# The gates' exponential in the first layer's experts, as a power of one half on GpSimd

### Which function is being tuned?

```python
def _L0_ffn_ref(x, W1, b1, W2, b2, Wg, bg):
    logits = jnp.einsum('bsd,de->bse', x, Wg) + bg
    probs = jax.nn.softmax(logits, axis=-1)
    top1 = jnp.argmax(probs, axis=-1)
    out = jnp.zeros_like(x)
    for e in range(E):                      # E = 8
        coef = jnp.where(top1 == e, probs[..., e], 0.0)[..., None]
        h = jax.nn.gelu(jnp.einsum('bsd,dh->bsh', x, W1[e]) + b1[e], approximate=False)
        y = jnp.einsum('bsh,hd->bsd', h, W2[e]) + b2[e]
        out = out + coef * y
    return out
...
x = x + _L0_ffn_ref(_layernorm(x, axis=-1), L0_ffn_W1, L0_ffn_b1, L0_ffn_W2, L0_ffn_b2, L0_ffn_Wg, L0_ffn_bg)
```

### Which lines change?

The exponential leaves ScalarE. VectorE multiplies the shifted logits by -log2(e), and GpSimd raises one half to that power, in a function of its own that stands behind tail in GpSimd's order.

```diff
@@ tokens_kept (ScalarE) @@
                 copy(XNT[:, :, :].rearrange("p a b -> p (a b)"), ps[:, 5, 0:2 * TILE]).then_inc(tail_xnT, 1)
-                act.wait_ge(tail_shifted, i + 1)
-                nc.scalar.activation(sm[:, :, 8:16], sm[:, :, 0:8], ACT.Exp).then_inc(tail_expd, 1)
@@ GpSimd @@
+            def gate_powers(i):
+                pool.wait_ge(tail_shifted, i + 1)
+                nc.gpsimd.tensor_tensor(sm[:, :, 8:16], CT[:, C_HALF:C_HALF + 2 * E].rearrange("p (u e) -> p u e", u=2),
+                                        sm[:, :, 0:8], ALU.pow).then_inc(tail_expd, 1)
+
             pool.wait_ge(cross_o, 4 + 1)
             tail(0, True)
             ln_pool(pool, LN_T)
             pool.wait_ge(cross_o, B + 1)
             tail(1)
+            gate_powers(0)
             ln_pool(pool, LN_T + 1)
             with pool.Fori(2, N2) as i:
                 tail(i)
+                gate_powers(i - 1)
                 norm_roots(LN_T + 3 * i - 4)
                 ln_pool(pool, LN_T + 3 * i - 2)
+            gate_powers(N2 - 1)
             norm_roots(LN_M + 2 * N2 - 4)
@@ gates (VectorE) @@
-                nc.vector.tensor_tensor(sm[:, :, 0:8], sm[:, :, 0:8], wide(sm[:, :, 16], E), ALU.subtract)\
+                step(nc.vector.tensor_tensor(sm[:, :, 0:8], sm[:, :, 0:8], wide(sm[:, :, 16], E), ALU.subtract))
+                nc.vector.tensor_scalar(sm[:, :, 0:8], sm[:, :, 0:8], -math.log2(math.e), None, ALU.mult)\
                     .then_inc(tail_shifted, 1)
                 dve.wait_ge(tail_expd, i + 1)
```

More of the change, by code:

```diff
@@ L1540, in heads @@
                     dve.wait_ge(tail_turned, 2 * i + u + 1)
-                    step = Steps(dve, tail_steps, 18 * i + 4 * u)
+                    step = Steps(dve, tail_steps, 19 * i + 4 * u)
                     got = ps[:, 5 + u, :].rearrange("p (j h g w) -> p j h g w", j=2, h=2, w=32)
@@ L1565, in route @@
             def route(i):
-                step = Steps(dve, tail_steps, 18 * i + 8)
+                step = Steps(dve, tail_steps, 19 * i + 8)
                 gates(i, step, sm[:, :, 24:32])
@@ L1571, in route @@
                 dve.wait_ge(tail_coef, i + 1)
-                assert step.n == 10, step.n
+                assert step.n == 11, step.n
             def experts(i, first=False, more=True):
```

### What did one profiled run look like?

One profiled execution on the slowest core, in us unless ns is written; L12 is line 12 of the kernel. 1 busy time (PEld: TensorE's weight loads), 2 busy tenths in 40 slices (PEclk: granted clock), 3 DMA queues, 4 the chain that ended last, 5 costly groups with the idle time before them and its releaser, 6 DMA issues.

```text
span 960.0 us, 26159 instructions
## 1 busy us (share of the span) xinstructions
PE 818.9 (85%) x10336; PEld 641.8 (67%) x10336; DVE 546.9 (57%) x1206; ACT 486.8 (51%) x732; POOL 263.6 (27%) x232
## 2 busy tenths in 40 slices
PE   6988764789999999999999989888787498866998
PEld 4877654266667676666777767776566487764687
DVE  1455181855666666666666633666577955435545
ACT  3474663276677676776767656444342232320332
POOL 3032233323333333333333200110332544520000
PEclk9999987689999999999999989999799799976999
DMA  7000007767788888888888735200001112200000
GB/s 240 2 1 0 0 16 132 138 181 137 158 174 174 169 171 174 176 176 176 172 168 173 139 93 182 61 0 1 23 1 45 55 79 89 90 22 0 2 1 19
DMA packets 74300, 91.49 MB, mean 95 GB/s; under 512 B 5500, under 2 KB 65924, under 8 KB 74244
## 3 DMA queue, kind: packets, MB, share of 16 engines
q1 hardware_dynamic: 74246, 90.73, 40.6%
HBM read 63.41 MB, written 18.91 MB: 86 GB/s over the span
## 4 chain that ended last, share of the span: by engine, by line
PE 46%; DMA 19%; issue 11%; DVE 7%; POOL 7%; ACT 6%; SPq 3%; POOLq 0%; ACTq 0%; DVEq 0%
PE ps L243 43%; DMA k_parts<-FW 10%; DMA arena<-k_parts 7%; SPq L392 3%; PE ps L467 3%; ACT arena L997 2%; POOL FW L316 1%; POOL FW L321 1%; POOL QS L1365 1%; ACT FW L1045 1%; ACT QS L1015 1%; POOL FW L319 1%; DMA arena<-in_ctx_t 1%; DMA X<-in_x 1%; POOL rstd L301 1%
## 5 line engine op out<-in xcount | busy, mean ns | idle before, releaser
L1406 DVE TENSOR_REDUCE arena<-ps 112x1 f32<-112x500 f32 x384 | 243.1, 674 | 161.0 <-PE ps L243 159.6
L243 PE MATMUL ps<-arena 125*32 125x112 f32 (+9 forms) x5744 | 307.3, 269 | 27.5 <-POOL arena L1358 11.0
L243 PEld LDWEIGHTS ps<-arena 125*32 125x32 f32 (+5 forms) x5744 | 239.0, 134 | 86.9 <-issue 71.0
L1122 ACT ACTIVATE arena<-ps 125x896 f32<-125x896 f32 x192 | 174.2, 917 | 79.0 <-PE ps L243 78.2
L243 PE MATMUL ps<-arena,QS 56*64 56x65 f32 (+2 forms) x1344 | 181.5, 294 | 31.8 <-DMA arena<-k_parts 10.6
L997 ACT ACTIVATE arena<-ps 125x512 f32<-125x512 f32 (+8 forms) x141 | 100.9, 727 | 170.5 <-PE ps L243 112.4
L243 PEld LDWEIGHTS ps<-QS,arena 97*125 97x125 bf16 x1536 | 110.8, 140 | 41.7 <-issue 39.7
L243 PEld LDWEIGHTS ps<-arena,QS 56*64 56x64 f32 (+3 forms) x1344 | 94.0, 156 | 59.0 <-issue 33.8
L243 PE MATMUL ps<-QS,arena 97*125 (+1 forms) x1536 | 126.0, 226 | 0.7 <-ACT QS L997 0.7
L316 POOL TENSOR_TENSOR FW<-FW 128x500 f32<-128x500 f32 x45 | 51.2, 1137 | 234.6 <-ACT FW L1045 234.6
L467 PE MATMUL ps<-CT,arena 128*128 128x128 f32 x312 | 45.7, 290 | 33.5 <-DVE arena L295 8.2
(11 more groups left out here) (156 smaller groups left out, 818.4 us busy)
## 6 DMA issues: line engine op xcount, KB each, us to landing
k_parts<-FW SPq DMA_DIRECT2D x48, 375.0 KB, 4.9
arena<-k_parts SPq DMA_DIRECT2D x48, 375.0 KB, 5.1
arena<-in_ctx_t SPq DMA_DIRECT2D x16, 750.0 KB, 5.3
arena<-k_parts SPq DMA_DIRECT2D x48, 250.0 KB, 5.6
QS<-arena SPq DMA_DIRECT2D x32, 256.0 KB, 2.4
arena<-k_parts SPq DMA_DIRECT2D x48, 125.0 KB, 5.8
arena<-in_l_w SPq DMA_DIRECT2D x1, 2048.0 KB, 12.2
FW<-in_f_w SPq DMA_DIRECT2D x1, 1024.0 KB
```

The source lines that it names most:

```text
L243: return nc.tensor.matmul(o, lhsT, rhs, start=start, stop=stop, **kw)
L1122: nc.scalar.activation(PX[kt % 3][0:KN].rearrange("p (a h) q -> p a (h q)", a=2), ps[0:KN, 2 * (kt % 2):2 * (kt % 2) + 2, 0:4 * XQ], ACT.E ...
L1406: nc.vector.tensor_reduce(MX[0:XQ, q % XG, q // XG:q // XG + 1], ps[0:XQ, 5 - q % 2 if opening else 5 + q % 2, 0:KC], AX.X, ALU.max)\
```

### What were the times without the change?

| what | value |
|---|---|
| median of 3 runs | 963.22 us (963.04 to 965.76) |
| profiled execution: time, span | 961.76 us, 960.0 us |
| busy over the span: PE, DVE, ACT, POOL | 85%, 57%, 51%, 27% |
| the experts' four passes | about 588 to 671 us of the span |
| table loads of ScalarE at line 1173 (Gelu) | 4, 1283 ns each |
| table loads of ScalarE at line 1164 (Exp) | 3, 1283 ns each |
| line 1173, Gelu, 64 times | 26.4 us busy, 471 ns each |
| line 1164, the gates' exponential, 4 times | 0.9 us busy, 216 ns each |

### What was expected?

The prediction took VectorE's in-order work behind the gates, which TensorE waits for, to bound the passes. Delays of 0, 2.95, 2.35 and 2.18 us gave 963.2 + 7.5 = 970.7 us; it predicted 970.6 us, between 967.5 and 973.5 us.

### What happened to the run time?

Run time went up by 1.1%.

| | before | after |
|---|---|---|
| median of 4 runs | 963.86 us (963.04 to 965.76) | 973.89 us (973.14 to 976.34) |
| profiled execution: time, span | 961.76, 960.0 us | 973.14, 971.3 us |
| busy PE, DVE, ACT, POOL | 85%, 57%, 51%, 27% | 84%, 56%, 50%, 28% |
| table loads of the stage (Gelu, Exp) | 4, 3 | 3, 0 |

The kernel is 1.11% slower: ratio 1.0111, 95% interval 1.0090 to 1.0132, so 8.7 to 12.7 us are lost.

The account below looks back on a forecast made before the run.

Parts of the forecast that it names:

- the size of the delay: Gates in each pass: power of 16 values 2.89 us, 3.22 us from subtraction to sum, so gates 2.95 us later.
- how much of it passes through: Experts' stage: delay less VectorE's idle time behind the gates leaves 0, 2.95, 2.35 and 2.18 us in passes one to four.
- the saved table loads: ScalarE: up to six loads of 1.28 us go; TensorE's first product up to 1.8 us earlier, given up at its next wait.
- the sum ended with the delays: End of the stage's passes: only VectorE's delays were added, 7.5 us in all; no second wait swallows the last pass's.
- The strongest way to the other side: GpSimd's power hardly grows beyond 9 values (1.8 us), VectorE's later waits shrink: some 0.7 us in three passes, about 965 us.

### Why was the prediction wrong?

**The main cause of the result.** Two things made the kernel slower, 963.86 to 973.89 us. The gates came 2.95 us later in each pass, because a power of 16 values on GpSimd (2.90 us) and a multiplication (0.21 us) replaced an exponential of 0.22 us on the path that VectorE must finish; that made the experts' stage 7.4 us longer. And TensorE has to wait for VectorE's sums of the first two experts before it makes the fifth expert's product; left idle there for 4.3 and 4.8 us in passes two and three and for 2.8 us in pass four, it came back at half its clock or soon fell to it; that added 6.0 us. Together the stage grew by 13.4 us in the profiled execution.

**Right: the size of the delay.** The prediction took powers of 2 and of 9 values (0.70 and 1.79 us) as a straight line and expected 2.89 us for 16; it took 2.90 us. From the end of the subtraction to the start of the sum it expected 3.22 us, and that was measured.

**Right in the sum, by luck in part: how much of it passes through.** The prediction took VectorE's idle time behind the gates off the delay and got 0, 2.95, 2.35 and 2.18 us for the four passes, 7.5 us in all. Measured up to the fifth product were 0, 2.57, 2.78 and 2.08 us, 7.4 us in all. The second pass had been given 0.38 us too much and the third 0.43 us too little, and the two cancel. In the second, 0.37 us of an idle time of 0.52 us in the next block's norms was used up, where the prediction had none. In the third, the 0.60 us before the heads was no slack: it was 0.55 us with the change too, put down to VectorE's own chain. A kernel that kept the exponential on ScalarE and let VectorE spend 2.94 us on copies whose result nobody used had the same stage (98.1 against 97.8 us), so neither a contention with GpSimd nor GpSimd's queue is part of it.

**Right in the main: the saved table loads buy nearly nothing.** The prediction let TensorE's first product come up to 1.8 us earlier and gave that up as swallowed by the next wait for VectorE. It came 0.45, 1.08 and 1.66 us earlier in passes two to four, and the fifth product was late all the same. With a copy in place of the exponential, and nothing put on GpSimd, the stage was only 1.0 us shorter and the kernel not measurably faster (ratio 0.9978, 0.9944 to 1.0012). Its count of up to six saved loads was too high: four of seven went. ScalarE has one function table through the stage now, but the Gelu load in the loop's body is still executed in each of the three passes, 1283 ns each time. The Trainium skill, "ScalarE activation tables: per-element evaluation and per-set limits", section "Table sets in the compiler and the runtime", says that the back end places the loads block by block. By that rule a load in a loop's body would stay even where the last round has left the right table, and the trace agrees with its three loads.

**The step that failed: the sum ended with the delays.** It counted 2.95 + 2.35 + 2.18 us and had no term for what TensorE's longer wait would do to its clock. The rows before had the waits at 1.33 and 0.98 us, and some 3 us more made them 4.3 and 4.8 us. The granted clock was 1.00 ahead of the wait in pass two, 0.81 over it and 0.50 in the 4.63 us behind it, in which TensorE did what had taken 2.47 us. From the fifth product to the end of the pass, passes two to four took 10.24, 9.67 and 8.79 us with the change, and 8.07, 7.51 and 7.14 us before it. With products whose results nobody reads put into these waits, the clock stayed at 1.00 behind them, the same parts took 8.07, 7.51 and 7.16 us, and the kernel took 969.8 us (ratio to the kernel before 1.0069, 1.0044 to 1.0094). What is left there, 7.2 us of the stage, is about the predicted sum. The forecast of 970.6 us was 3.3 us under the measured 973.89 us; 0.6 us of that lie in the median of the kernel before, 963.86 us with a fourth run where it was 963.22 us. The Trainium skill, "TensorE: Matmul & The Clock Gate", section "HAM oscillation — how this bites in real kernels", describes bursts parted by waits for data in which the gate falls back, so that each burst starts cold. The trace agrees in passes two and three, with a granted clock of 0.50 behind waits of 4.34 and 4.84 us.

**A sign of it stood in the profile before.** In the kernel before, the granted clock was 0.56 over the first 3.46 us of hidden values in pass three. It cost next to nothing, since VectorE set the time up to the fifth product: the part took 14.63 us, and 14.57 us in the kernel with a copy in place of the exponential, where the clock was 1.00 there. Behind the fifth product TensorE sets the time, and there the half clock counted.

**The strongest way to the other side did not come.** A power that hardly grows beyond 9 values would have been seen at 1.8 us. It grew by 0.157 us a value. With the power cut to 2 values the kernel was back at the old time within its interval (ratio 1.0009, 0.9985 to 1.0033).

**What stays open.** The stage is 13.4 us longer in the profile, and a kernel with the same delay on VectorE has a stage 13.7 us longer. The medians differ by only 10.0 us (8.7 to 12.7 by the interval). Outside the stage the instructions are the same, yet that part took 873.5 us in the changed kernel's profile and 873.5 to 877.5 us over the six kernels profiled. So the 2.1 us between the growth of the stage and that of the span are of a size with such scatter; 1.7 us of them lie ahead of the stage, which begins at 586.90 us before and at 585.21 us after the change. Of the other executions only the mean granted clock over the whole span is known: it was 0.930 to 0.935 with the change and 0.928 to 0.940 with the filled waits (mean of the runs 0.933 and 0.936), against 0.931 to 0.941 (mean 0.936) in 25 runs of the kernel before. That fits a loss of clock outside the profiled execution too, but the ranges overlap. What decides, beside its length, whether a wait is followed by a slow stretch stays open as well.

### What carries over to other kernels?

An operation moved off an engine to save it time is priced by the chain that waits for its result, not by the engine it leaves: read the idle time of the next consumer behind it, pass by pass. Ask of each idle time whether the later arrival can really use it up; one of 0.60 us here could not. Then add up the wait that TensorE will have. Where that grows from one to over four microseconds, and TensorE sets the time behind it, price the work there at half clock too, which here nearly doubled what the stage lost. Look for stretches of low granted clock in the profile before the change. And count table loads in the body of a loop by their executions: the one in this loop's body stayed, though no other table was used in the loop.

### What did the runs show of the hardware?

- Waits of TensorE of 4.34 and 4.84 us (the change) and of 4.13 and 4.42 us (14 copies on VectorE in place of the power) were followed by 4.4 to 4.6 us at a granted clock of 0.50. The return to full clock came by itself while TensorE worked.
- A shorter wait can cost too, and later. With a power of 2 values, after a stretch of 2.75 us in which the clock still read 1.00, it fell while the products behind already ran (0.63 over the next 2.75 us). With waits of 2.14 and 2.64 us the work from the fifth product to the end of the pass took 1.10 and 1.54 us longer than before the change. In the last pass a wait of 1.41 us cost nothing, and one of 1.93 us, with the 14 copies, cost as much as 2.82 us did with the change (1.65 us).
- The length of the wait does not decide alone: after the same two waits of TensorE (1.3 and 1.65 us) the start of the third pass ran at 0.56 in the kernel before and at 1.00 in the one with a copy in place of the exponential.
- A half clock cost time only where TensorE set the pace: 14.63 against 14.57 us up to the fifth product of pass three with and without it, but 10.24 against 8.07 us from the fifth product on in pass two.
- GpSimd's power takes 0.70, 1.79 and 2.90 us for 2, 9 and 16 values in each of 128 partitions: about 0.157 us a value and 0.38 us besides, the same in a loop and outside it.
